# Loading order of the dense weights, and the place of one matrix's sign pass, at the head of an attention, feed-forward and expert kernel

**Trace summary.** How to read it: one execution, slowest core, us unless ns; L and a number is a source line. 1 busy time by engine, 2 the same in 40 slices (tenths; PEclk the granted TensorE clock), 3 DMA queues, 4 the chain that set the end, 5 groups by cost and what they waited for, 6 DMA issues and landing times. The chain is left out here.

```text
span 1473.4 us, 25277 instructions
## 1 busy us (share of the span) xinstructions
PE 1151.3 (78%) x7838; PEld 669.0 (45%) x7839; DVE 853.7 (58%) x3205; ACT 545.0 (37%) x1005; POOL 642.0 (44%) x680
## 2 busy tenths in 40 slices
PE   3284898898898897888897878750698999999980
PEld 2041653653653653653653633520454555555540
DVE  6468774875875865855854854343344554555542
ACT  3323246245345344344354344330232333333330
POOL 2200355644644753743752643754133444444440
PEclk9577899999999999998999889785799999999995
DMA  9713634935936936836836725535999999777769
GB/s 337 165 35 51 205 117 114 318 115 118 321 107 130 334 114 129 314 102 130 293 99 128 253 85 180 181 112 205 395 358 352 247 271 200 139 135 137 135 96 342
DMA packets 137634, 279.85 MB, mean 190 GB/s; under 512 B 15165, under 2 KB 50693, under 8 KB 137162
## 3 DMA queue, kind: packets, MB, share of 16 engines
q1 hardware_dynamic: 74170, 120.97, 28.0%
q10 hardware_dynamic: 44304, 115.09, 22.9%
q0 software_dynamic: 19072, 42.68, 14.6%
HBM read 174.75 MB, written 117.32 MB: 198 GB/s over the span
## 5 line engine op out<-in xcount | busy, mean ns | idle before, releaser
L1741 PE MATMUL bank<-ring,xT 128*128 x1140 | 218.0, 328 | 17.4 <-issue 13.2
L530 POOL TENSOR_TENSOR chunks<-chunks 128x512 f16<-128x512 f32 (+1 forms) x192 | 192.1, 1030 | 71.2 <-ACT chunks L681 71.1
L1203 DVE CUSTOM_DVE_ANT_0 probs<-bank,mask_q 128x256 f16<-128x256 f32 x512 | 189.6, 419 | 29.6 <-issue 27.7
L1662 POOL DMA_INDIRECT acc_dram<-y,index x95 | 147.9, 1557 | 29.6 <-issue 20.8
L657 ACT ACTIVATE probs<-bank 128x1024 f32<-128x1024 f32 x128 | 128.4, 1027 | 74.4 <-PE bank L919 66.1
L1741 PEld LDWEIGHTS bank<-ring,xT 128*128 128x128 f16 x1140 | 107.5, 97 | 100.6 <-issue 58.3
L897 PE MATMUL bank<-k_stack,q_stack 65*128 65x256 f16 x512 | 108.3, 297 | 55.2 <-DMA q_stack<-q_dram 29.4
L1772 PE MATMUL bank<-ring,hT 128*128 x475 | 118.0, 379 | 0.5 <-DVE hT L1905 0.5
L916 PE MATMUL bank<-mask_k,ident 128*128 128x512 f16 x256 | 99.9, 390 | 20.5 <-DMA q_stack<-m_dram 12.1
L1661 POOL TENSOR_TENSOR last_nothing<-ones 1x1 f16<-1x1 f16 x95 | 18.4, 194 | 213.6 <-ACT y L1693 114.0
L1005 PE MATMUL bank<-late,w1t 128*128 128x256 f16 x704 | 102.4, 294 | 3.4 <-ACT late L705 3.3
(11 more groups left out here) (246 smaller groups left out, 2161.0 us busy)
## 6 DMA issues: line engine op xcount, KB each, us to landing
w_dram<-chunks ACTq DMA_DIRECT2D x66, 640.0 KB, 3.5
ring<-w_dram SPq DMA_DIRECT2D x32, 1280.0 KB, 10.9
x_rows<-xs_dram ACTq DMA_DIRECT2D x95, 264.0 KB, 4.7
chunks<-gu ACTq DMA_DIRECT2D x64, 384.0 KB, 4.8
xs_dram<-zeros_dram SPq DMA_DIRECT2D x8, 1056.0 KB, 15.0
q_stack<-q_dram SPq DMA_DIRECT2D x32, 256.0 KB, 8.0
chunks<-da ACTq DMA_DIRECT2D x32, 256.0 KB, 5.4
chunks<-db ACTq DMA_DIRECT2D x64, 128.0 KB, 5.3
```

The lines of the kernel that those rows point to most:

```text
L530: ins = pool.tensor_tensor(dst, src, high, ALU.subtract)
L1203: last = dve.tensor_tensor_reduce(out=biased_scores[:, 2 * (u % 2) + r], in0=bank[:, 6 + u % 2, r * SEQ:(r + 1) * SEQ], in1=mask_q[:, qt, ...
L1662: pool.indirect_dma_start(out=acc_dram[u % 2], out_offset=bass.IndirectOffsetOnAxis(ap=index[:, u], axis=0), in_=y32[:, u % XBUFS, :], in_ ...
L1741: last = pe.matmul(bank[:, 2 + u % 2, 0:GU], xT[:, u % XBUFS, lp, ft, :], columns(slot, ft // 2, rp, ft % 2 * GU, GU), start=(ft == 0 and ...
```

**Starting point.**

| what | before |
|---|---|
| median of 3 runs | 1468.89 us |
| the profiled execution's time | 1475.13 us |
| its span | 1473.4 us |
| TensorE busy (matmul) | 1151.3 us, 78% |
| VectorE busy | 853.7 us, 58% |
| ScalarE busy | 545.0 us, 37% |
| GpSimd busy | 642.0 us, 44% |
| mean granted TensorE clock | 0.904 of full speed |

**Reference program.**

```python
x = x + xattn(layernorm(x), ctx, ...)        # q, k, v projections, 32 heads, masks, softmax, Wo
x = x + ffn(layernorm(x), w1, w3, w2)        # below
x = x + channel_attention(layernorm(x), ctx, ctx)
x = x + experts(layernorm(x), router_w, gate_w, up_w, down_w)   # top 4 of 32

def ternary_quant(w):                        # of each whole matrix, 1365 x 512
    s = mean(abs(w))
    return clip(round(w / s), -1, 1) * s     # a sign matrix (-1, 0, 1) and one scale
ffn: h1 = x @ w1q.T; h3 = x @ w3q.T; y = (silu(h1) * h3) @ w2q.T
```

**Modification.** SyncE issues w2, the output weights and the router weights only once the first stacks have landed. TensorE totals w1 and w3 right after the first queries, and w2 where all three were totalled. VectorE writes the signs of w1 after the normalising of batch 1 and before the first `reduce_a`; the signs of w3 and w2 stay where all three were. The signs of w1 wait for the totals of w1 and of w3.

```diff
         for ft in range(FT):
             sp.dma_start(w3_parts[ft], w3_d[:, ft]).then_inc(ternary_loaded[1], 16)
-        sp.wait_ge(s["w2_zeroed"], 1)
-        sp.dma_start(w2_raw[:, 0:HT - 1, :],
-                     w2_d[0:(HT - 1) * P].rearrange("(t p) d -> p t d", p=P)).then_inc(ternary_loaded[2], 16)
-        sp.dma_start(w2_raw[0:TAIL, HT - 1, :], w2_d[(HT - 1) * P:HIDDEN]).then_inc(ternary_loaded[2], 16)
-        for i in (3, 4):
-            sp.dma_start(raw[i], split[i][0]).then_inc(s["last_loaded"], 16)
         sp.wait_ge(s["counts_zeroed"], 1)
...
         stack_keys_queries(0)
+
+        sp.wait_ge(s["k_stacked"], 80)
+        sp.wait_ge(s["q_stacked"], 64)
+        sp.wait_ge(s["w2_zeroed"], 1)
+        sp.dma_start(w2_raw[:, 0:HT - 1, :],
+                     w2_d[0:(HT - 1) * P].rearrange("(t p) d -> p t d", p=P)).then_inc(ternary_loaded[2], 16)
+        sp.dma_start(w2_raw[0:TAIL, HT - 1, :], w2_d[(HT - 1) * P:HIDDEN]).then_inc(ternary_loaded[2], 16)
+        for i in (3, 4):
+            sp.dma_start(raw[i], split[i][0]).then_inc(s["last_loaded"], 16)
...
             if not back:
-                total_magnitudes()
+                total_magnitudes((2,))
...
         queries(0)
+        pe.wait_ge(s["q_split"], FT)
+        total_magnitudes((0, 1))
         all_steps(step)
...
             if not back:
-                ternary_signs()
+                ternary_signs((1, 2))
+                ternary_scales()
...
-                dve.wait_ge(s["totals_made"], i + 1)
+                dve.wait_ge(s["totals_made"], (2, 3, 3)[i])
...
         front_norm(1)
+        ternary_signs((0,))
         dve.wait_ge(s["zeros_stored"], 16 * (FT + 1))
         all_steps(step)
```

More of the change, by code:

```diff
@@ L1120, in step, with total_magnitudes @@
                 turn(xn, (2, 3), "transposed", "xn_ready", (c * 6 + 1, c * 6 + 2))
-        def total_magnitudes():
-            for i in range(3):
+        def total_magnitudes(which):
+            for i in which:
                 pe.wait_ge(s["magnitudes_made"], (i + 1) * FT)
@@ L1453, in chained, with ternary_signs @@
             dve.wait_ge(s["pre_step"], count[0])
-        def ternary_signs():
-            for i, (parts_, dsts) in enumerate(ternary):
-                dve.wait_ge(s["totals_made"], i + 1)
+        def ternary_signs(which):
+            for i in which:
+                parts_, dsts = ternary[i]
+                dve.wait_ge(s["totals_made"], (2, 3, 3)[i])
                 chained(dve.tensor_reduce(sums[:, i:i + 1], bank[:, 4, i * FT:(i + 1) * FT], AX.X, ALU.add))
@@ L1472, in ternary_signs, with ternary_scales @@
                 dve.wait_ge(s["ternary_made"], i + 1)
+        def ternary_scales():
             dve.tensor_scalar(half_s1[:], scales[:, 0:1], 0.5, None, ALU.mult)
```

**Estimate beforehand.** Two waits were taken to bound the kernel: the first reduction's for the stacks, and TensorE's for the divided attention output. Gains of 7 plus 10.3 us, about 17.5 us, gave 1451.5 us, 8 in 10 between 1446 and 1459 us.

**Outcome.** Run time went down by 1.4%.

| what | before | with the change |
|---|---|---|
| first comparison, median (range) | 1469.54 us (1468.68 to 1473.44) | 1450.35 us (1444.32 to 1457.25) |
| its ratio, 95% interval | | 0.9856 (0.9824 to 0.9888) |
| second comparison, median (range) | 1471.83 us (1465.68 to 1479.29) | 1456.29 us (1448.24 to 1461.90) |
| its ratio, 95% interval | | 0.9883 (0.9848 to 0.9918) |
| the profiled execution's time, and its span | 1475.13, 1473.4 us | 1457.25, 1455.5 us |

The kernel is faster: 19 us by the medians of the first comparison, 16 us by those of the second. The two traces place the gain in the first 145 us: the division starts 143.38 - 123.86 = 19.5 us earlier, and the expert layer is still 1025.3 - 1005.7 = 19.6 us ahead. The span ends 17.9 us ahead, since the expert layer took 1.7 us longer in this execution.

What follows compares the result with a forecast made beforehand.

Steps and rivals of the forecast that it cites:

- the stacks stand behind the second matrix and the output weights in one queue: Before the first reduction of the scores, at 61.18 us: the stacks' store and re-load queue behind those weights.
- the stacks would land near 48 us: Loads moved back: query store out at about 33 us (about 4 us), then about 11 us to read 1.3 MB of stacks.
- the sums of absolute values end near 43 us, the signs near 54 us, and the reductions start 7 us earlier: Before the first reduction: eight ScalarE sums from about 32 us, then VectorE's first-matrix signs of 6.6 and 3.7 us.
- 10.3 us of VectorE's work go from ahead of the division: Ahead of the divided attention output: the first matrix's signs, 6.6 and 3.7 us, are gone from VectorE there.
- TensorE's wait of 17.1 us swallows them: At the divided attention output: TensorE's 17.1 us of idling can absorb all of the 10.3 us taken from VectorE.
- the two add up to 17.5 us: Whole gain: 7 us at the first reduction plus 10.3 us ahead of the attention output, about 17.5 us.
- The first term: At the first reduction of the scores: the reductions start 7 us earlier than before.
- the second 0.9 us too small: Ahead of the attention output: 10.3 us of VectorE's sign work gone, absorbed by TensorE's wait.
- the later second matrix costs nothing: Second matrix, loaded later: in and summed near 65 us, its signs asked for only after 90 us.
- from there on every step is only shifted: After the attention output: all later steps keep their lengths and come about 17.5 us earlier.
- The way to the other side: Second scores: longer waiting keeps TensorE's clock low, some 25 us of work takes twice as long, near 1477 us; slower 0.03.

**Why the prediction was right, and where a term was off.**

The forecast was 1451.5 us, between 1446 and 1459 us; measured were 1450.35 us in the first comparison and 1456.29 us in the second. That the first came within 1.2 us is partly luck: the gain at the division was 2.0 us larger than forecast, and the medians of the same kernel differ by 5.9 us. The steps one by one:

- That the stacks stand behind the second matrix and the output weights in one queue, and that the first reduction waits for them: right. With those loads moved back and nothing else, the first reduction started at 51.62 us instead of 61.18, and the kernel took 1463.16 instead of 1471.83 us.
- That the stacks would land near 48 us: they came 3 us later, since TensorE could begin the first scores at 50.98 us. The term was mis-sized: the store and re-load were put at 4 and 11 us, and took 4.9 us from the issue of the query store (33.25 us) to that of the query stacks, and 12.8 us from there to the first scores. The re-load was sized by a rate of 119 GB/s, and between 40 and 50 us the queues moved 86 GB/s. With the change this costs nothing, because VectorE is busy with signs until 54.76 us.
- That the sums of absolute values end near 43 us, the signs near 54 us, and the reductions start 7 us earlier: ScalarE's last sum ended at 42.89 us, the signs at 54.76 us, the reductions started 6.4 us earlier.
- That 10.3 us of VectorE's work go from ahead of the division and that TensorE's wait of 17.1 us swallows them: right. The stretch from the first sign pass behind the maxima to the division shrank by 11.2 us (the compares, plus the short steps and gaps of one pass), and TensorE's wait fell to 3.3 us. With the signs moved and the loads left in place, the kernel took 1461.18 us against 1471.83.
- That the two add up to 17.5 us: the division came 19.5 us earlier. The first term was 0.6 us too large and the second 0.9 us too small, and a term was missing: the stretch between the first reduction and the first later sign pass was 1.9 us shorter. TensorE totalled all three matrices there before, and one with the change: from the turn of the maxima to the next transposes it took 86.44 - 85.03 = 1.4 us, and 79.15 - 78.59 = 0.6 us. The rest, about 1.1 us, goes with the clock in the projections behind it: before, it was still at 0.50 (1.2 GHz) at 92 us, 7 us after the maxima were turned; with the change it left that level after 4 us, and the products for keys and values took 2.50 and 1.50 instead of 2.77 and 2.29 us. TensorE's timeline, before and then after (L904 and L907 turn the maxima, L1126 and L1129 total the matrices):

```profile
85.03 0.47 PE L904 MATMUL bank<-ident,row_max 128*128 128x128 f32 x1 [0.87 <-DVE row_max L1203]
85.30 1.28 PE L1126 MATMUL bank<-part_sums,chunks 128*128 128x4 f32 x6
86.44 1.95 PE L856 MATMUL bank<-ident,xin 128*128 128x128 f32 x8
88.18 2.77 PE L847 MATMUL bank<-ctxT,wk 128*128 128x256 f16 x12
90.74 2.29 PE L847 MATMUL bank<-wv,ctxT 128*128 128x128 f16 x24
```
```profile
78.59 0.47 PE L907 MATMUL bank<-ident,row_max 128*128 128x128 f32 x1 [0.87 <-DVE row_max L1208]
78.86 0.43 PE L1129 MATMUL bank<-part_sums,chunks 128*128 128x4 f32 x2
79.15 1.95 PE L859 MATMUL bank<-ident,xin 128*128 128x128 f32 x8
80.89 2.50 PE L850 MATMUL bank<-ctxT,wk 128*128 128x256 f16 x12
83.22 1.50 PE L850 MATMUL bank<-wv,ctxT 128*128 128x128 f16 x24
```

Windows of 1 us (length; busy time of TensorE's matmuls, its weight loads, VectorE, ScalarE, GpSimd; granted clock, DMA share, GB/s), before and then after:

```profile
91.00:92.00 1.00, 1.00 (x12) 1.00 (x10) 0.00 (x0) 0.00 (x0) 0.00 (x0) 0.50 0.47 160
92.00:93.00 1.00, 1.00 (x17) 0.99 (x15) 0.00 (x0) 0.00 (x0) 0.00 (x0) 0.81 0.08 17
```
```profile
81.60:82.60 1.00, 1.00 (x7) 0.69 (x6) 1.00 (x3) 0.18 (x1) 0.00 (x0) 0.50 0.77 111
82.60:83.60 1.00, 1.00 (x12) 0.87 (x11) 0.49 (x3) 0.00 (x0) 0.00 (x0) 0.81 0.59 209
```

- That the later second matrix costs nothing: right. Its sums ended at 68.4 us, near the 65 forecast, and its signs were begun at 104.13 us.
- That from there on every step is only shifted: right in sum for these two executions, which were 20.0 us ahead when the first batch's slots, the places of its rows in the expert layer, were ready (269.8 and 249.8 us), 19.6 us at the expert layer, 17.9 us at the end. Single steps differ by more, with the granted clock (what stays open, below).
- The way to the other side, the low clock through all of the second scores, which would have cost some 25 us, came for a few us only and cost nothing: from 93.2 to 96.6 us the clock was at 0.50 and the products of the scores took 0.61 to 0.63 us instead of 0.38, from 100 to 110 us it was 1.00, from 110 to 120 us 0.86, and TensorE was done with the scores and the values' products at 122.6 us, before VectorE divided.

The main cause: two waits in the head of the kernel were shortened one after the other. The stacks came 9.5 us sooner, because 3.8 MB of weights that nobody needed yet no longer stood ahead of them; and one sign pass of 11.2 us went from where TensorE waited for VectorE to where VectorE was waiting for sums and stacks. The loads alone brought the division forward by 10.9 us, the signs alone by 11.5 us, both together by 19.5 us; the pair is worth less than the sum, because with both halves the sign pass outlasts the stacks and holds the first reduction to 54.82 us, where the loads alone had it at 51.62. That the signs pay by filling a wait, and not by being moved, was shown by moving a second pass ahead as well: it delayed the first reduction by 12.1 us, and the division by 9.3 us.

What stays open: the five profiled executions with all or a part of the change took between 876.6 and 883.7 us from the division to the expert layer, the kernel before 881.9 us, and times of one kernel spread over 13 us and more. The change's two shortest executions of the first comparison (1444.32, 1446.03 us) had a mean granted clock of 0.916 and 0.917, the two longest (1454.67, 1457.25 us) 0.910 and 0.911; in the second comparison one of 1452.73 us had 0.907. So the clock goes with part of it. Single steps of the dense layers show it more closely, whichever the kernel: between the moments when the slots of the second and of the third batch were ready, the six traces have 105.5 and 106.1 us at a mean granted clock of 0.99 and 0.98, 107.1 us at 0.96, and 108.7 to 108.9 us at 0.95; one batch later 106.3 us at 0.97 and 112.1 us at 0.93. From the division to the first batch's slots the kernel with a second sign pass moved ahead took 121.8 us at 0.96, the others 125.9 to 126.7 us at 0.90 to 0.92, and so it made up 4.1 us on the change there. Why the clock fell in one step of one execution and not in another is not shown.

**What to carry to other kernels.**

In a queue that is worked in order, a load costs whatever stands behind it (here 3.8 MB of weights cost the stacks 9.5 us): put what is needed last at the end, even when it is loaded for the same stage. Before moving work out of a critical stretch, find the wait that it will fill and measure its length; work beyond that length only turns the wait round, from one engine to the other. And check what the other engines do at the new place, above all GpSimd beside VectorE.

**What the runs showed of the hardware.**

With the signs moved and the loads left in place, a VectorE compare of 128x1365 elements that takes 0.94 us elsewhere took 4.60 us, while GpSimd's subtraction over 128x2048 ran (5.13 us, against 4.06 us in the kernel before). The compare's extra 3.66 us is nearly the subtraction's own time, which fits the two running one behind the other; it was seen once, in one execution. The Trainium skill, page "SBUF — State Buffer", section "SBUF: two separate sides", says that GpSimd and VectorE, the latter in its two-port modes or with two inputs in SBUF, share a pair of ports as an exclusive lock, and that the later one "fully blocks". This trace fits it: 0.94 and 4.60 us. GpSimd was slower there too: its next two instructions took 1.05 and 3.53 us beside the sign pass, and 0.43 and 2.34 us in the kernel before.
